# Layer 1 of a two-layer graph network: rows of the static slots picked in fp32, four steps a bucket

**Profile.** How to read it: one execution, slowest core, us unless ns; L and a number is a source line. 1 busy time by engine, 2 the same in 40 slices (tenths; PEclk the granted TensorE clock), 3 DMA queues, 4 the chain that set the end, 5 groups by cost and what they waited for, 6 DMA issues and landing times. The chain is left out here.

```text
span 4771.5 us, 105464 instructions
## 1 busy us (share of the span) xinstructions
PE 3530.9 (74%) x25676; PEld 2894.0 (61%) x25677; DVE 3674.4 (77%) x10193; ACT 2190.4 (46%) x5630; POOL 3070.3 (64%) x3150
## 2 busy tenths in 40 slices
PE   6567677777777771999997288588888787878787
PEld 4455555555555551888887177576666666666666
DVE  3888888888888888888887666587777777777776
ACT  3455555555555552555554144344344343434343
POOL 2677777777777771666664000177777777777776
PEclk9788888888888885999999699899999999999999
DMA  5344444434444441787877644322222222222222
GB/s 139 104 109 109 107 111 107 112 107 108 111 108 109 108 108 41 197 201 197 200 198 196 215 133 125 108 61 61 62 60 62 60 62 60 62 60 62 60 62 53
DMA packets 495005, 514.94 MB, mean 108 GB/s; under 512 B 264565, under 2 KB 393409, under 8 KB 494935
## 3 DMA queue, kind: packets, MB, share of 16 engines
q1 hardware_dynamic: 357382, 274.50, 20.3%
q0 software_dynamic: 100432, 205.17, 18.9%
q10 hardware_dynamic: 37121, 34.46, 2.2%
HBM read 345.02 MB, written 168.82 MB: 108 GB/s over the span
## 5 line engine op out<-in xcount | busy, mean ns | idle before, releaser
L2307 POOL DMA_INDIRECT g_h_row<-h_table,g_at_dst x1323 | 1268.3, 959 | 408.2 <-issue 406.7
L831 POOL DMA_INDIRECT w_src_row<-node_table,w_at_src x1099 | 1106.5, 1007 | 340.2 <-issue 274.5
L2412 PE MATMUL g_ps<-g_h_row,g_same 128*128 128x129 f32 x5292 | 693.9, 281 | 156.8 <-DMA g_h_row<-h_table,g_at_dst 118.1
L2412 PEld LDWEIGHTS g_ps<-g_h_row,g_same 128*128 128x128 f32 x5292 | 631.9, 192 | 248.3 <-issue 146.1
L1510 PE MATMUL w_pw<-w_weighed,w_row_in 128*128 128x224 f32 x3140 | 635.7, 358 | 61.5 <-DMA w_row_in<-gathered 52.9
L1524 POOL DMA_INDIRECT w_row_in<-node_table,w_at_late x471 | 467.7, 993 | 316.4 <-issue 129.4
L1510 PEld LDWEIGHTS w_pw<-w_weighed,w_row_in 128*128 128x128 f32 x3140 | 586.9, 191 | 118.1 <-issue 114.5
L942 PE MATMUL w_pr<-ident_b,w_slots 128*56 128x128 bf16 x1570 | 166.3, 245 | 504.4 <-ACT w_apart L884 465.4
L1479 ACT ACTIVATE w_weighed<-w_put,aberr 128x56 f32<-128x56 f32 x1570 | 398.8, 329 | 302.8 <-DVE w_put L1446 302.8
L2398 PE MATMUL g_pw<-g_held,g_pick 128*128 x1764 | 387.8, 329 | 184.0 <-DVE g_win_row L2529 67.5
L2505 DVE TENSOR_SCALAR g_same<-g_iota_f,g_lo,g_record 128x256 f32<-128x256 f32 x1323 | 485.8, 421 | 0.0
(11 more groups left out here) (317 smaller groups left out, 6516.1 us busy)
## 6 DMA issues: line engine op xcount, KB each, us to landing
gathered<-w_src_row SPq DMA_DIRECT2D x157, 462.0 KB
w_row_in<-gathered SPq DMA_DIRECT2D x157, 462.0 KB
aggT<-w_total SPq DMA_DIRECT2D x157, 224.0 KB
aggT<-w_zeros ACTq DMA_DIRECT2D x157, 159.5 KB
a_in<-aggT SPq DMA_DIRECT2D x50, 500.0 KB, 5.6
a_again<-aggT SPq DMA_DIRECT2D x24, 1024.0 KB, 6.6
g_h_row<-h_table,g_at_dst POOLq DMA_INDIRECT x1323, 2.5
w_src_row<-node_table,w_at_src POOLq DMA_INDIRECT x1099
```

The lines of the kernel that those rows point to most:

```text
L831: pool.indirect_dma_start(src_row[q.h][:, k, :], None, node_table, bass.IndirectOffsetOnAxis(ap=at_src[q.h][:, k:k + 1], axis=0),).then_in ...
L2307: pool.indirect_dma_start(h_row[r][:, j, 0:F], None, h1_table, bass.IndirectOffsetOnAxis(ap=at_dst[r][:, j:j + 1], axis=0),).then_inc(rows ...
L2412: last = nc.tensor.matmul(ps[q.h][t][:, :], same[r][:, j, t * P:(t + 1) * P], h_row[r][:, j, :], start=(r == 0 and j == 0), stop=False, sk ...
```

**Timings so far.**

- median of the runs: 4767.38 us
- the profiled execution: 4773.2 us
- its span, first to last instruction: 4771.5 us
- mean granted TensorE clock: 0.905
- busy share of the span: PE, DVE, ACT, POOL: 74%, 77%, 46%, 64%
- instructions: PE, DVE, ACT, POOL: 25676, 10193, 5630, 3150

**Computes.**

```python
deg = segment_sum(edge_weight, row)        # row = src, col = dst
deg = where(deg < 0.5, deg + 1.0, deg)
h = relu(x @ W.T + b)
out = segment_sum((edge_weight / deg[row])[:, None] * h[col], row)
x = layernorm(x + out)
```

**Patch.** Constants: `BLOCKED` 12 to 16 (so 48 chunks lie in static slots instead of 36), `DENSE_TILES` 27 to 24, `HELD_TILES` 26 to 34, a region four places longer at its end; `PARTS` 3 to 4. So a bucket has four steps of 6 dense tiles (sub-groups of 2) and 4 slots. `held` is fp32 and the load writes it straight, the split goes. `pick` is fp32, a pick moves 128 fp32 columns, and the four slots of a step share one PSUM bank. ACT copies them out by one instruction (`take_rows`) where DVE added parts. One fp32 number, the node's distance from the window's first tile, is spread where two bf16 ones were. On PE the four picks stand together, and the spreads of the next step stand behind the first dense sums.

```diff
@@ -16,11 +16,11 @@
-BLOCKED = 12
+BLOCKED = 16
...
-DENSE_TILES = 27
+DENSE_TILES = 24
...
-HELD_TILES = 26
+HELD_TILES = 34
@@ -121,7 +121,7 @@
-    REGION = BLOCKED * P + DENSE + CELL + 4
+    REGION = BLOCKED * P + DENSE + CELL + 8
@@ -2123,12 +2123,12 @@
-    PARTS = 3
+    PARTS = 4
...
-    assert PT * PARTS == DENSE_TILES and PW * PARTS == BLOCKED and SUB * 3 == PT and PW == 4
+    assert PT * PARTS == DENSE_TILES and PW * PARTS == BLOCKED and SUB * 3 == PT and PW * F <= 512
@@ -2137,14 +2137,13 @@
-    in_tile = [tensor(ctx, f"g_in_tile{h}", [P, BLOCKED], BF16) for h in range(2)]
-    of_tile = [tensor(ctx, f"g_of_tile{h}", [P, BLOCKED], BF16) for h in range(2)]
...
+    from_first = [tensor(ctx, f"g_from_first{h}", [P, BLOCKED]) for h in range(2)]
...
-    held = tensor(ctx, "g_held", [P, HELD_TILES, 3, F], BF16)
-    pick = [tensor(ctx, f"g_pick{e}", [P, PW, BLOCKS, P], BF16) for e in range(2)]
+    held = tensor(ctx, "g_held", [P, HELD_TILES, F])
+    pick = [tensor(ctx, f"g_pick{e}", [P, PW, BLOCKS, P]) for e in range(2)]
@@ -2164,17 +2163,17 @@
-    pw = [bank(ctx, f"g_pw{j}", [P, 3, F]) for j in range(2)]
+    pw = [bank(ctx, f"g_pw{e}", [P, PW, F]) for e in range(2)]
@@ -2219,7 +2210,7 @@
-        return (q.h + r) % 2
+        return (PARTS * q.h + r) % 2
@@ -2273,8 +2264,9 @@
-            after(sp, held_ready, j)
-            sp.dma_start(load_h, h1_table[j * HP * P:(j + 1) * HP * P, :]
+            half = HELD_TILES // 2
+            sp.dma_start(held[:, j * half:(j + 1) * half, :],
+                         h1_table[j * half * P:(j + 1) * half * P, :]
@@ -2335,6 +2327,14 @@
+        def take_rows(q, r):
+            if outside(q):
+                return
+            n, e = step(q, r), even(q, r)
+            act.wait_ge(picked, n + 1)
+            after(act, win_summed, n - 1)
+            nc.scalar.copy(win_row[e][:, :, 0:F], pw[e][:, :, :]).then_inc(rows_taken, 1)
+
@@ -2350,18 +2350,16 @@
-            weigh_windows(*later(q, 0))
-            root(q.back(1))
-            weigh_windows(*later(q, 1))
-            store(q.back(1))
-            weigh_windows(*later(q, 2))
-
+            for r in range(PARTS):
+                take_rows(q, r)
+                weigh_windows(*later(q, r))
+                if r == 0:
+                    root(q.back(1))
+                if r == 1:
+                    store(q.back(1))
+
+        act.wait_ge(win_ones_ready, 2)
...
-        for j in range(2):
-            act.wait_ge(held_in, 16 * (j + 1))
-            nc.scalar.copy(held[:, j * HP:(j + 1) * HP, 0, :], load_h).then_inc(high_ready, 1)
-            act.wait_ge(rest_ready, j + 1)
-            nc.scalar.copy(held[:, j * HP:(j + 1) * HP, 1, :], rest_h).then_inc(middle_ready, 1)
@@ -2379,26 +2377,26 @@
-                at = slice(r * PW + j, r * PW + j + 1)
-                nc.tensor.matmul(sp_[e][:, j, :], in_tile[q.h][:, at].to_broadcast([P, P]),
-                                 ident_b[:, :], start=True, stop=False)
-                last = nc.tensor.matmul(sp_[e][:, j, :], of_tile[q.h][:, at].to_broadcast([P, P]),
-                                        ident_b[:, :], start=False, stop=True)
+                last = nc.tensor.matmul(
+                    sp_[e][:, j, :],
+                    from_first[q.h][:, r * PW + j:r * PW + j + 1].to_broadcast([P, P]),
+                    ident[:, :], start=True, stop=True)
...
-        def pick_rows(q, r, j):
+        def pick_rows(q, r):
...
-            tile = pe.value_load(win_tile[0:1, r * PW + j:r * PW + j + 1], min_val=0,
-                                 max_val=HELD_TILES - BLOCKS)
-            if j == 0:
-                pe.wait_ge(pick_ready, n + 1)
-            after(pe, reduced, PW * n + j - 1)
-            for i in range(BLOCKS):
-                last = nc.tensor.matmul(
-                    pw[j % 2][:, :, :].rearrange("p s f -> p (s f)"), pick[e][:, j, i, :],
-                    held[:, bass.ds(tile + i, 1), :, :].rearrange("p t s f -> p (t s f)"),
-                    start=(i == 0), stop=(i == BLOCKS - 1))
+            for j in range(PW):
+                tile = pe.value_load(win_tile[0:1, r * PW + j:r * PW + j + 1], min_val=0,
+                                     max_val=HELD_TILES - BLOCKS)
+                if j == 0:
+                    pe.wait_ge(pick_ready, n + 1)
+                    after(pe, rows_taken, n - 1)
+                for i in range(BLOCKS):
+                    last = nc.tensor.matmul(
+                        pw[e][:, j, :], pick[e][:, j, i, :],
+                        held[:, bass.ds(tile + i, 1), :].rearrange("p t f -> p (t f)"),
+                        start=(i == 0), stop=(i == BLOCKS - 1))
@@ -2418,8 +2416,8 @@
+            pe.wait_ge(rows_taken, n + 1)
...
-                pe.wait_ge(reduced, PW * n + j + 1)
@@ -2431,18 +2429,15 @@
             if outside(q):
                 return
             for r in range(PARTS):
-                pick_rows(q, r, 0)
-                pick_rows(q, r, 1)
+                pick_rows(q, r)
                 sum_dense(q, r, 0)
-                pick_rows(q, r, 2)
+                spread_nodes(*later(q, r))
                 sum_dense(q, r, 1)
-                pick_rows(q, r, 3)
                 sum_dense(q, r, 2)
-                spread_nodes(*later(q, r))
                 sum_windows(q, r)
 
         spread_nodes(Quad(0, 0), 0)
-        pe.wait_ge(held_ready, 2)
+        pe.wait_ge(held_in, 32)
         buckets(pe, body)
 
     @block.vector
@@ -2466,17 +2461,13 @@
+            nc.vector.tensor_scalar(win_lo[:, :], win_code[:, :], BUCKET - 1, None,
...
-            nc.vector.tensor_copy(in_tile[q.h][:, :], win_bits[1][:, :])
-            nc.vector.tensor_tensor(of_tile[q.h][:, :], win_bits[2][:, :], win_base[:, :],
+            chain.link(nc.vector.tensor_scalar(neg_lo[q.h][:, :], win_lo[:, :], -1.0, None,
+                                               ALU.mult))
+            nc.vector.tensor_tensor(from_first[q.h][:, :], win_dst[:, :], win_base[:, :],
@@ -2513,22 +2504,12 @@
-            after(dve, picked, PW * (n - 1))
+            after(dve, picked, n - 1)
...
-
-        def add_parts(q, r, j):
-
-            n, e = step(q, r), even(q, r)
-            if j == 0:
-                after(dve, win_summed, n - 1)
-            dve.wait_ge(picked, PW * n + j + 1)
-            nc.vector.tensor_reduce(win_row[e][:, j, 0:F],
-                                    pw[j % 2][:, :, :].rearrange("p s f -> p f s"),
-                                    axis=AX.X, op=ALU.add).then_inc(reduced, 1)
@@ -2581,17 +2562,10 @@
 
         def body(q):
             for r in range(PARTS):
-                if not outside(q):
-                    add_parts(q, r, 0)
-                    add_parts(q, r, 1)
                 spread_weights(*later(q, r), 0)
-                if not outside(q):
-                    add_parts(q, r, 2)
+                match(*later(q, r))
                 spread_weights(*later(q, r), 1)
-                if not outside(q):
-                    add_parts(q, r, 3)
                 spread_weights(*later(q, r), 2)
-                match(*later(q, r))
                 unpack(q.back(-1), r)
                 if r == 0:
                     sum_up(q.back(1))
```

More of the change, by code:

```diff
@@ L2139, in resnorm_gnn @@
                 win_dst = tensor(ctx, "g_win_dst", [P, BLOCKED], I32)
-                win_bits = [tensor(ctx, f"g_win_bits{j}", [P, BLOCKED], I32) for j in range(3)]
-                in_tile = [tensor(ctx, f"g_in_tile{h}", [P, BLOCKED], BF16) for h in range(2)]
-                of_tile = [tensor(ctx, f"g_of_tile{h}", [P, BLOCKED], BF16) for h in range(2)]
+                win_lo = tensor(ctx, "g_win_lo", [P, BLOCKED], I32)
+                from_first = [tensor(ctx, f"g_from_first{h}", [P, BLOCKED]) for h in range(2)]
                 neg_lo = [tensor(ctx, f"g_neg_lo{h}", [P, BLOCKED]) for h in range(2)]
@@ L2166, in resnorm_gnn @@
                 sp_ = [bank(ctx, f"g_sp{e}", [P, PW, P]) for e in range(2)]
[L2167 removed]
+                pw = [bank(ctx, f"g_pw{e}", [P, PW, F]) for e in range(2)]
                 (iota_made, iota_ready, ones_ready, unpack_step, unpacked, lo_ready, win_step, win_unpacked,
[L2169 removed]
+                 spread, pick_ready, picked, rows_taken, win_apart, win_equal, win_same_ready, same_ready,
                  dense_summed, win_summed, norm_step, y_ready, dev_ready, rooted, last_step,
[L2171 removed]
+                 result_ready, win_ones_ready) = (
                     sem(ctx, f"g_{n}") for n in (
                         "iota_made", "iota_ready", "ones_ready", "unpack_step", "unpacked", "lo_ready",
[L2174 removed]
+                        "win_step", "win_unpacked", "spread", "pick_ready", "picked", "rows_taken",
                         "win_apart", "win_equal", "win_same_ready", "same_ready", "dense_summed",
                         "win_summed", "norm_step", "y_ready", "dev_ready", "rooted", "last_step",
[L2177 removed]
+                        "result_ready", "win_ones_ready"))
```

(8 more changed lines are left out.)

8 lines of the change are left out of this document (1 added, 7 removed).

**Forecast.** POOL's gathers bound the kernel, PE afterwards: start 3093 + 2.6 half clock + 196 x 8.44 + 7 turns - 0.9 = 4755.9 for PE's last sum, span 4767.7, 4764 us on the median; range 4700 to 4840.

**After the run.** Faster: a run takes 0.71% less time than it did.

The changed kernel takes **4732.24 us** (median of 4 runs, 4730.53 to 4736.23) against 4767.30 for the kernel before: ratio 0.9929, 95% interval 0.9916 to 0.9941, or 35 us. The profiled execution took 4736.23 us, its span is 4734.6, 36.9 less than before. The forecast was a span of 4767.7 and 4764 on the median: the sign and the range hold, the size was too small by 33 us of span.

The account below looks back on a forecast made before the run.

Parts of the forecast that it names:

- POOL bound before, PE after: Whole loop over 49 buckets: POOL's gathers fall from 34.1 to 30.3 us a bucket, below PE's floor of 32.3.
- 72 x 0.112 = 8.06 us: PE's work in one step: picks 24, spreads 8, dense sums 24, window sums 16 fp32 instructions, 0.112 us each.
- the sequencer's term: PE's sequencer reading tile numbers for four picks in a row: fourth pick late, gap 0.38 us, step 8.44.
- 0.95: Time in us from the sequencer's read for a step's first pick to that pick's first weight load, waits included.
- 1.08 for hiccups: Pick-to-pick time in us when PE is empty, taken slightly above the 1.06 and 1.07 read from the trace.
- 22 turns at 0.3 are 7 us: Loop turns on PE's sequencer: at least a 0.22 us branch each, 7 us added to the sum.
- I take 3093: Time in us of PE's first pick: two larger loads one after the other; 3088 if they overlap.
- Rival A: Sequencer's tile reads hidden by a longer lead or overlap: step 8.06, 81 us less, 4683; 13 in 100.
- Rival B: g_pick late after the bucket's turn, PE loses its lead: 49 us, 4813; in every step 4960; 13 in 100.
- in every step 196 us: Cost if g_pick came late in all steps, about 1.0 us each, giving 4960.
- DVE, ACT: DVE some 5 us a bucket lighter, g_pick still 1.76 us; ACT 5.2 of 8.44 us a step; cost 0.
- PE near 95% busy: Sign to look for in the profile's middle stretches, with the chain on lines of PE.

**Why the prediction was right in its mechanism and short in its size.**

- **POOL bound before, PE after.** Right, and shown from both sides: 24 gathers a bucket alone give 186 us; in the changed kernel PE is full and 8 instructions fewer a step move the end. POOL's new waits end with the unpacked records, not with the dense sums that the forecast named.
- **The work of a step, "72 x 0.112 = 8.06 us".** Measured 8.04 without reads (0.1117 each). The fp32 pick's price, taken from an fp32 128x128 group, held.
- **The step that failed: the sequencer's term, "0.95 + 3 x 1.08 = 4.19 ... Gap 0.38 a step".** Its mechanism is the one that the experiments show: three picks hidden, the fourth late. Its size was too large. Counted the same way, the first pick's register work starts at 4006.3, so its load could stand 0.1 later (that distance is in the earlier trace rows), at 4006.4; the fourth pick's stands at 4009.56, 3 x 1.05 behind it. The 0.95 is about right from the read's own start at 4005.4, but I counted it from the start of the window sums at 4005.52, though the read of before began ahead of them too; and the "1.08 for hiccups" lay above the rows' 1.06 and 1.07. Together the fourth pick comes 4.04 us after the sums begin instead of 4.19, against 3.80 that PE's own work wants: 0.24. With a lead that nearly covers the reads, an error of 0.15 in 4.19 is 40% of the gap: 196 x 0.14 = 27 us.
- **The turns, "22 turns at 0.3 are 7 us".** 0.5 each, 11 us: the branch also costs the third pick its lead. The gaps and turns together are 58 us where 81 were forecast (196 x 0.38 + 7): the 27 above, less 4 that the turns took more. With these 23 and 4 for the step's work (0.02 x 196), 27 of the 29 us that the stage missed are accounted for.
- **The start, "I take 3093".** 3089.5: the two loads of g_held mostly overlapped (issued from 3078.9 on, 7.2 us to landing). Both ends, 3088 and 3093, were named; the nearer one was the other. The half clock was over by 3105, a loss of some 2 us (0.86 over 15 us) for the 2.6 taken.
- **Rival A** (4683, reads hidden) did not occur in this order, but its time was right: with picks two by two the stage is 53 us shorter, and 4732 less 53 is 4679. The Trainium skill ("TensorE: Matmul & The Clock Gate", the section on the array being 16 blocks of 32x32) gives TensorE's queue a depth of 64. The trace again shows the first read standing just ahead of 16 loads, 4005.4 against 4005.52, so the lead ended there once more, and the measured lead decides.
- **Rival B** did not occur. Its slack was 0.6 us by the forecast and is 0.5 in the step shown with the result: g_pick ends at 4005.80, and the sequencer asks for it at 4006.3. The forecast let PE lose its lead from 0.9 us of lateness on; in the run without dense sums 1, 0.4 us cost two late picks in every step. With the spread put back it costs 260 us, where "in every step 196 us" was written: the three bare reads are there as said, 0.3 to 0.4 each, but the wait ahead of the first pick, for which the forecast's 1.0 a step left 0.2, is 0.42 in that run's lines.
- **DVE, ACT.** g_pick with an fp32 result takes 1.76 us as before, DVE is 5.1 us a bucket lighter (310.6 of 400 at 34.1 us a bucket against 257.1 at 33.3), ACT works 5.1 us a step for 5.2 forecast; neither is waited for by PE.
- **"PE near 95% busy"** was no good sign to look for: it reads 99.7%, since the modelled ends of matmuls cover a gap of 0.24. The gap shows in the weight loads alone.

The forecast lay 0.07% under the median before and gave 0.42 to a gain of over 0.2%, 0.22 to no change and 0.36 to a loss; the first of these came. The mechanism was foreseen, but the sign was no firm call: it hung on 0.05 us in a step.

**What to carry to other kernels.**

Relief for the engine that binds is worth only the distance to the next one: count the next engine's instructions a step first, here 72 x 0.112 against 6 gathers. Where matmuls take an address from a register, put other matmuls between two such groups: eight of them between the second and third pick were worth 53 us, with no instruction added or removed. And where two engines hand a bank back and forth, a floor made of one engine's step is no bound: with the sizes alone, one step a bucket took 10.1 us where the others took 8.0. Look at the turn of the loop apart from the other steps: it cost that kernel another 77 us, for a reason that stays open.

**What was not expected of the hardware.**

- A tile number read by TensorE's sequencer occupies it 0.30 us (298 to 308 ns), and picks that each need one follow at 1.04 to 1.07 us when nothing covers them, though the six loads of a pick take 0.67.
- Gathers of 128 rows took 959 ns in the mean beside the kernel before's VectorE and 950 to 952 beside the changed one's; over 1323 that is 9 to 12 us on the engine that binds. The mean was 954 with added reductions, on another chip; the cause is open.
- The first bf16 load behind a group of fp32 ones keeps the fp32 pitch: 0.11 us, then 0.055.
- In the kernel with the sizes alone VectorE took 3.0 to 3.6 us from its loop branch to its next operation at 21 turns, and 0.5 in every other kernel here. The cause is open.
